# Attention b of a four-layer block: the transposes of four heads spread over three PSUM banks, and the V projection moved behind the output projection

## Chip, cores and metric

One NeuronCore of a Trainium2 chip runs the whole program. The metric is the time of one execution on the device in microseconds, over several runs; beside it stands one execution taken by the hardware profiler, whose records are read below. The five engines are called as in the profile: PE (TensorE, with PEld for its weight loads), DVE (VectorE), ACT (ScalarE), POOL (GpSimd) and SP (SyncE).

## What is computed

The input x is 16 x 256 x 128 (batch, token, channel). Four residual layers follow one another: attention a, an expert layer (FFN), attention b, and the expert layer once more. The change touches attention b only, which is, cut to what matters:

```python
x = x + attn_b(layernorm(x))          # 16 batches of 256 tokens, C = 128
def attn_b(x, w_q, w_k, w_v, w_o):    # H = 16 heads, DK = DV = 64
    q, k, v = (einsum('ntc,hdc->nhtd', x, w) for w in (w_q, w_k, w_v))
    a = einsum('nhtd,nhsd->nhts', q, k) / sqrt(64)
    a = where(t < s, -inf, a)         # causal mask
    a = softmax(a, -1)
    y = einsum('nhts,nhsd->nthd', a, v).reshape(n, t, H * DV)
    return y @ w_o
```

## The kernel before

Every engine has its own instruction list, and semaphores tie them together; the order on each engine is written out by hand. Attention b is one function `attn_b(s, u, q0, q1)` for each of PE (line 1043), ACT (494), DVE (803) and POOL (368). A stage `s` handles a batch in flight: `hb = s - 1` is the batch whose heads are being projected and scored, `fb = s - 2` the one being finished, `gb = s - 3` the one whose router logits for the second expert layer are made, and batch `s` gets its layer norm and its transposed input. Stages 1 to 3 and 16 to 18 are written out with constants (`peeled`); 4 to 15 run in hardware loops of two stages (`turns`) with register values in their waits. Each stage has four **steps** `q` = 0 to 3, and a step handles four heads, a quad.

Within a step three quads overlap. The step projects Q and K for the four heads of quad `q` and computes their scores at its end. Of the quad scored one step ago (batch `b`, quad `t`) it runs the softmax of all four heads and finishes the first two, called **new0** and **new1** here (heads 4t, 4t+1). Of the quad scored two steps ago it finishes the last two, called **old2** and **old3** (pair `pair` of batch `bb`). To finish a head means: three 128x128 transposes on PE of the normalised probabilities (`transposes`, line 1055: `pb` to a PSUM bank), a copy of them to SBUF by DVE (`pT_copy`, line 825, 128x384), and, for two heads together, the product with V on PE (`product`, line 1064) with a copy to `yT` by ACT (`y_copy`, line 518).

The softmax of a head goes round the engines: scores on PE (line 1076), mask and maximum on DVE (`maximum`, line 811), exponential on ACT (`exp`, lines 503 and 505), reciprocal on DVE (`reciprocal`, line 820), scaling on POOL (lines 376 and 378), and then the transposes.

PSUM has eight banks: 0 to 3 hold the scores of the four heads (`S_BANKS`; 1 is also `ONCE_BANK` for the odd work of a stage), 4 is `T_BANK`, 5 `QK_BANK`, 6 `OUT_BANK`, 7 `V_BANK`.

The list of PE for a step, before:

1. transposes of old2 to `T_BANK` (line 1088), Q/K projection of the first two heads to `QK_BANK` (1094; six float32r matmuls, recorded under lines 910 to 912), transposes of old3 to `T_BANK` again (1097), which wait for the copy of old2:

```python
pe.wait_ge(b_pT, bb * H + (2 * pair + 1))
transposes(bb, 2 * pair + 1, T_BANK)
```

2. V projection of the quad to `V_BANK` (six matmuls, 1101), Q/K projection of the other two heads (1105, six matmuls), which waits for ACT's copy of the first (`qk_copy`, line 512), and the output projection of two earlier pairs (1114, eight matmuls);
3. transposes of new0 to `T_BANK` (1122), odd work by step (router transposes 917 at q = 1, router logits 923 at q = 2, transposes of the next batch's input 1133 at q = 3), transposes of new1 to `S_BANKS[0]` (1136);
4. the product of the old pair to `T_BANK` (1142), which waits until the copy of new0 has emptied that bank, the product of the new pair to `QK_BANK` (1149), and the scores of four heads (1158, 1159).

DVE's list: maximum new0, copy old2, maximum new1, copy old3, reciprocal of new0, maximum of the third head, reciprocal of new1, maximum of the fourth, at q = 2 the addition to X (line 841), copies of new0 and new1, reciprocal of the third head, layer-norm work by step, reciprocal of the fourth. ACT's list: exp new0, qk_copy, exp new1, copy of V to `vb` (531), exp third, odd copies, qk_copy, exp fourth, two y_copies. POOL scales the four heads in order, has one or two small copies a stage, and in stage 13 a scatter by DMA behind each head.

## Time and profile before

| | |
|---|---|
| median of 3 runs | 921.99 us (918.3 to 922.69) |
| the profiled execution | 918.88 us, of which the span of the records 917.1 us |
| busy share of the span | PE 88%, PEld 76%, DVE 72%, ACT 60%, POOL 49% |
| mean granted TensorE clock | 0.959 |
| attention b, first to last scores | 250.8 to 783.7 us |
| one step of four heads | about 8.1 us; 64 steps |

Times in the rows further down are microseconds from the start of the span. A timeline row gives start, duration, engine, line, operation, output<-input, shape, count, and in brackets how long the engine was idle before and what released it. PE's matmuls overlap: a row of 0.28 us is followed by the next one 0.12 us later, so starts are subtracted from starts. "PE busy" counts that overlap as busy, and a short wait disappears in it.

### The profile page before, as it was taken

Reading aid. Unit: us, or ns where it says so; the run is one execution under the profiler, and the core shown is the slowest. Engines: PE = TensorE matmul, PEld = TensorE weight load, DVE = VectorE, ACT = ScalarE, POOL = GpSimd, SP = SyncE. Lnnn points to the kernel's source line nnn. Section 1 sums busy time; section 2 is a strip of 40 time slices with the busy share of each in tenths; the row PEclk is TensorE's granted clock in tenths of the full one; section 3 lists DMA queues with packets and bytes.
Section 4 is the critical chain, followed back from the end, with each engine's and each line's share of the span. In section 5 each row is a group of like instructions: output and inputs, shape, how many; then the busy total and the mean of one; then the engine's idle time right before and its main releaser. Section 6 shows DMA issues by size and latency. Waiting matters only on the chain.

```text
span 917.1 us, 24260 instructions
## 1 busy us (share of the span) xinstructions
PE 807.4 (88%) x6756; PEld 698.9 (76%) x6756; DVE 658.9 (72%) x2713; ACT 554.5 (60%) x2009; POOL 445.5 (49%) x771
## 2 busy tenths in 40 slices
PE   4887675999889999989999999969889999679992
PEld 3776564999878887878878878858768888479992
DVE  4798866666577777767777777787666776576665
ACT  2444343666577776766767767647656777346661
POOL 3333372777544444534444444424774444337762
PEclk9999885999999999999999999989999999979996
DMA  9910012133110000000000000000001000003125
GB/s 327 331 59 0 3 34 79 47 119 96 32 46 2 2 1 3 3 3 1 1 2 0 1 1 1 0 1 3 22 29 67 0 0 2 1 18 115 51 91 154
DMA packets 25937, 40.05 MB, mean 44 GB/s; under 512 B 4656, under 2 KB 17584, under 8 KB 24816
## 3 DMA queue, kind: packets, MB, share of 16 engines
q1 hardware_dynamic: 20848, 28.76, 9.7%
q0 software_dynamic: 4992, 10.27, 3.4%
q8 instruction: 29, 0.48, 0.2%
q14 instruction: 68, 0.56, 0.2%
HBM read 20.58 MB, written 18.43 MB: 43 GB/s over the span
## 4 chain that ended last, share of the span: by engine, by line
PE 66%; DVE 7%; issue 5%; POOL 2%; ACT 1%; DMA 1%; DVEq 1%; SPq 0%; ACTq 0%; POOLq 0%
PE PS L1064 9%; PE PS L1076 9%; PE PS L1024 9%; PE PS L1055 9%; PE PS L1033 9%; PE PS L1114 6%; PE PS L910 5%; PE PS L911 4%; PE PS L912 4%; DVE pT L825 3%; PE PS L1016 1%; POOL xs_dram L321 1%; POOL pb L376 1%; POOL pb L378 1%; DMA TOK<-yt_dram 1%
## 5 line engine op out<-in xcount | busy, mean ns | idle before, releaser
L376 POOL TENSOR_SCALAR pb<-pb,rib 128x128 f32<-128x128 f32 x256 | 99.7, 390 | 283.2 <-DVE rib L820 282.5
L811 DVE CUSTOM_DVE_ANT_0 PS<-PS,CST 128x128 f32<-128x128 f32 (+1 forms) x512 | 171.6, 377 | 67.8 <-PE PS L1076 59.9
L825 DVE COPY pT<-PS 128x384 f32<-128x384 f32 x256 | 140.4, 557 | 59.6 <-PE PS L1055 56.3
L503 ACT ACTIVATE pb<-PS,nbb 128x128 f32<-128x128 f32 x256 | 96.4, 376 | 108.4 <-DVE nbb L811 102.7
L1055 PE MATMUL PS<-CST,pb 128*128 128x128 f32 x768 | 133.5, 285 | 21.1 <-DVE pT L825 11.3
L477 ACT ACTIVATE yT<-PS,w1b 128x128 f32<-128x128 f32 x368 | 105.2, 368 | 67.1 <-PE PS L1024 67.1
L1055 PEld LDWEIGHTS PS<-CST,pb 128*128 128x128 f32 x768 | 85.3, 143 | 58.2 <-issue 34.2
L378 POOL TENSOR_SCALAR pb<-pb,rib 128x256 f32<-128x256 f32 x256 | 123.0, 481 | 0.0
L505 ACT ACTIVATE pb<-PS,nbb 128x256 f32<-128x256 f32 x256 | 121.9, 476 | 0.0
L337 POOL DMA_INDIRECT yt_dram<-XY x92 | 93.8, 1020 | 36.4 <-DVE XY L758 19.2
L1064 PE MATMUL PS<-pT,vb 128*64 128x256 f32 (+1 forms) x1024 | 99.2, 334 | 8.0 <-DVE pT L825 5.2
L1024 PE MATMUL PS<-pb,w1b 128*128 128x128 f32 x736 | 102.1, 283 | 0.2 <-issue 0.2
L1076 PE MATMUL PS<-qk 64*128 64x128 f32 (+1 forms) x1024 | 101.3, 337 | 0.0
L1033 PE MATMUL PS<-yT 128*128 128x128 f32 x736 | 98.9, 278 | 0.7 <-ACT yT L477 0.7
L1064 PEld LDWEIGHTS PS<-pT,vb 128*64 128x64 f32 x1024 | 63.1, 136 | 43.0 <-DVE pT L825 21.8
L1024 PEld LDWEIGHTS PS<-pb,w1b 128*128 128x128 f32 x736 | 92.8, 198 | 1.2 <-issue 0.3
L1033 PEld LDWEIGHTS PS<-yT 128*128 128x128 f32 x736 | 91.1, 195 | 1.1 <-ACT yT L477 1.1
L321 POOL DMA_INDIRECT xs_dram<-TOK,POS x64 | 66.2, 1034 | 50.5 <-DVE TE L741 34.5
L1076 PEld LDWEIGHTS PS<-qk 64*128 64x128 f32 x1024 | 72.5, 187 | 14.0 <-issue 7.0
L910 PE MATMUL PS<-xh,WQKh 128*128 128x256 f32 x256 | 78.7, 307 | 3.2 <-DVE WVBl L888 2.3
L512 ACT COPY qk<-PS 128x512 f32<-128x512 f32 x128 | 75.5, 590 | 3.7 <-PE PS L912 3.2
L811 DVE DVE_READ_ACCUMULATOR2_ANT nbb<- 128x1 f32 x512 | 72.6, 142 | 0.1
(130 smaller groups left out, 1684.0 us busy)
## 6 DMA issues: line engine op xcount, KB each, us to landing
xs_dram<-XY SPq DMA_DIRECT2D x4, 1483.5 KB, 13.7
XY<-xs_dram SPq DMA_DIRECT2D x4, 1225.5 KB, 5.9
W1S<-in_W SPq DMA_DIRECT2D x1, 2048.0 KB, 20.2
W2S<-in_W SPq DMA_DIRECT2D x4, 512.0 KB, 7.8
out_dram<-X SPq DMA_DIRECT2D x8, 256.0 KB, 4.1
yt_dram<-XY POOLq DMA_INDIRECT x92, 2.6
XY<-xs_dram SPq DMA_DIRECT2D x4, 258.0 KB, 2.9
xs_dram<-TOK,POS POOLq DMA_INDIRECT x64, 2.4
```

The costliest lines, as they stand in the source:

```text
L376: nc.gpsimd.tensor_scalar(pb[:, i, 0:P], pb[:, i, 0:P], rib[:, i, 0:1], 1.0, ALU.mult, ALU.mult)
L378: nc.gpsimd.tensor_scalar(pb[:, i, P:3 * P], pb[:, i, P:3 * P], rib[:, i, 1:2], 1.0, ALU.mult, ALU.mult).then_inc(b_p, 1)
L477: last = nc.scalar.activation(hT[:, v, c, :], PS[:, v, c * P:(c + 1) * P], ACT.Gelu, bias=w1b1[:, v, F + c:F + c + 1])
L505: nc.scalar.activation(pb[:, r, P:3 * P], PS[:, bank, P:3 * P], ACT.Exp, bias=nbb[:, r, 1:2], scale=-1.0, accum_out=rsb[:, r, 1:2]).then_i ...
L811: last = nc.vector.tensor_tensor_reduce(ps, ps, CST[:, m:m + c1 - c0], -SCALE_B, HIGHEST, ALU.add, ALU.min, nbb[:, hh % 4, c0 // P:c0 // P ...
L825: nc.vector.tensor_copy(pT[:, hh % 4, :], PS[:, bank, 0:3 * P]).then_inc(b_pT, 1)
L910: mm(ps, one_pass(lhs[0]), one_pass(rhs[0]), start=True, stop=False)
L1024: last = mm(PS[:, v, c * P:(c + 1) * P], w1b1[:, v, c * P:(c + 1) * P], xsT[:, v, :], start=True, stop=True)
L1033: last = mm(PS[:, 6 + w, 0:D], hT[:, w, c, :], w2b2[:, r, c * D:(c + 1) * D], start=c == 0, stop=c == FC - 1)
L1055: last = tr(PS[:, bank, c * P:(c + 1) * P], pb[:, hh % 4, c * P:(c + 1) * P], ident)
L1064: last = mm(PS[i * DK:(i + 1) * DK, bank, k0:M], vb[:, v if b is hb else u, c, hh * DK:(hh + 1) * DK], pT[:, hh % 4, a0:a1], start=c == 0, ...
L1076: last = mm(PS[:, S_BANKS[2 * half + i], c0:c0 + k1], qk[r, half, 0, q0:q0 + P], qk[r, half, 1, 0:k1], start=True, stop=True)
```

## The change

On PE the transposes of old2 and old3 come one behind the other at the head of the step, to `T_BANK` and `V_BANK`; the output projection comes before the V projection and the second Q/K projection; new0 goes to `S_BANKS[0]` and new1 to `T_BANK`; the old pair's product goes to `QK_BANK`, the new pair's to `T_BANK`. DVE and ACT get a new order that fits: both first maxima ahead of the first copy, the reciprocal of the third head ahead of the copies of new0 and new1, the second qk_copy right behind the third exp, the V copy behind the odd copies. No instruction is added or removed but waits; POOL's and SP's lists stay as they are.

```diff
--- before.py
+++ after.py
@@ -522,30 +522,29 @@
                     b, t = (hb, q - 1) if q >= 1 else (fb, QUADS - 1)
                     if has(b):
                         exp(b, 4 * t)
+                        exp(b, 4 * t + 1)
                     if has(hb):
                         qk_copy(n, 0)
                     if has(b):
-                        exp(b, 4 * t + 1)
+                        exp(b, 4 * t + 2)
                     if has(hb):
-                        act.wait_ge(b_v_ps, hb * QUADS + (q + 1))
-                        nc.scalar.copy(vb[:, v, :, q * M:(q + 1) * M],
-                                       PS[:, V_BANK, :].rearrange("p (t c) -> p t c", t=TPB)).then_inc(b_v, 1)
-                    if has(b):
-                        exp(b, 4 * t + 2)
+                        qk_copy(n + 1, 1)
                     if q == 1 and has(gb):
                         router_copy(gb + NB, v, ONCE_BANK)
                     if q == 3 and has(s):
                         act.wait_ge(b_xT_ps, s + 1)
                         nc.scalar.copy(one_pass(xh[:, u, :]), PS[:, ONCE_BANK, 0:M]).then_inc(b_xT, 1)
                     if has(hb):
-                        qk_copy(n + 1, 1)
+                        act.wait_ge(b_v_ps, hb * QUADS + (q + 1))
+                        nc.scalar.copy(vb[:, v, :, q * M:(q + 1) * M],
+                                       PS[:, V_BANK, :].rearrange("p (t c) -> p t c", t=TPB)).then_inc(b_v, 1)
                     if has(b):
                         exp(b, 4 * t + 3)
                     bb, pair = (hb, 2 * q - 3) if q >= 2 else (fb, 2 * q + 5)
                     if has(bb):
-                        y_copy(bb, pair, T_BANK)
+                        y_copy(bb, pair, QK_BANK)
                     if has(b):
-                        y_copy(b, 2 * t, QK_BANK)
+                        y_copy(b, 2 * t, T_BANK)
 
             peeled(attn_a, 0, 8)
             turns(act, attn_a, 8, 14)
@@ -827,31 +826,34 @@
                 for q in range(q0, q1):
                     b, t = (hb, q - 1) if q >= 1 else (fb, QUADS - 1)
                     bb, pair = (hb, 2 * q - 3) if q >= 2 else (fb, 2 * q + 5)
-                    for i in range(2):
-                        if has(b):
-                            maximum(b, 4 * t + i)
-                        if has(bb):
-                            pT_copy(bb, 2 * pair + i, T_BANK)
-                    for i in range(2):
-                        if has(b):
-                            reciprocal(b, 4 * t + i)
-                            maximum(b, 4 * t + 2 + i)
+                    if has(b):
+                        maximum(b, 4 * t)
+                        maximum(b, 4 * t + 1)
+                    if has(bb):
+                        pT_copy(bb, 2 * pair, T_BANK)
+                    if has(b):
+                        reciprocal(b, 4 * t)
+                    if has(bb):
+                        pT_copy(bb, 2 * pair + 1, V_BANK)
+                    if has(b):
+                        maximum(b, 4 * t + 2)
+                        reciprocal(b, 4 * t + 1)
+                        maximum(b, 4 * t + 3)
                     if q == 2 and has(fb):
                         dve.wait_ge(b_out_ps, fb + 1)
                         nc.vector.tensor_tensor(X[:, ds(TPB * fb, TPB), :],
                                                 PS[:, OUT_BANK, 0:TPB * D].rearrange("p (t d) -> p t d", t=TPB),
                                                 X[:, ds(TPB * fb, TPB), :], ALU.add).then_inc(b_x, 1)
                     if has(b):
-                        pT_copy(b, 4 * t, T_BANK)
-                        pT_copy(b, 4 * t + 1, S_BANKS[0])
+                        reciprocal(b, 4 * t + 2)
+                        pT_copy(b, 4 * t, S_BANKS[0])
+                        pT_copy(b, 4 * t + 1, T_BANK)
                     if q == 2 and has(gb):
                         logits(gb + NB, TPB * gb, ONCE_BANK)
                     if q == 3 and has(s):
                         dve.wait_ge(b_xT, s + 1)
                         nc.vector.tensor_tensor(one_pass(xl[:, u, :]), PS[:, ONCE_BANK, 0:M], xh[:, u, :],
                                                 ALU.subtract).then_inc(b_xl, 1)
-                    if has(b):
-                        reciprocal(b, 4 * t + 2)
                     if q == 0 and has(s):
                         if fixed(s) and s in (0, GB):
                             dve.wait_ge(gathered[s // GB], 16)
@@ -1084,25 +1086,16 @@
                     x_ = (xh[:, v, :], xl[:, v, :])
 
                     if has(bb):
-                        wait(pe, b_y, bb * NPAIR + (pair - 1))
+                        wait(pe, b_y, bb * NPAIR + pair)
                         transposes(bb, 2 * pair, T_BANK)
+                        pe.wait_ge(b_v, hb * QUADS + q if has(hb) else NB * QUADS)
+                        transposes(bb, 2 * pair + 1, V_BANK)
                     if has(hb):
                         if q == 0:
                             pe.wait_ge(b_xT, hb + 1)
                             pe.wait_ge(b_xl, hb + 1)
-                        wait(pe, b_y, n - 3)
+                        wait(pe, b_y, n - 4)
                         qk_project(2 * q, x_)
-                    if has(bb):
-                        pe.wait_ge(b_pT, bb * H + (2 * pair + 1))
-                        transposes(bb, 2 * pair + 1, T_BANK)
-                    if has(hb):
-                        wait(pe, b_v, hb * QUADS + q)
-                        for i in range(TPB):
-                            last = split(PS[:, V_BANK, i * M:(i + 1) * M], [a[:, i * P:(i + 1) * P] for a in x_],
-                                         [w_[:, q * M:(q + 1) * M] for w_ in (WVBh, WVBl)])
-                        last.then_inc(b_v_ps, 1)
-                        pe.wait_ge(b_qk, n + 1)
-                        qk_project(2 * q + 1, x_)
 
                     ob, k0, slot = (hb, 0, v) if q == 3 else (fb, 2 * q + 2, u)
                     if has(ob):
@@ -1116,10 +1109,18 @@
                                           skip_group_check=True)
                         if q == 2:
                             last.then_inc(b_out_ps, 1)
+                    if has(bb):
+                        pe.wait_ge(b_pT, bb * H + (2 * pair + 2))
+                    if has(hb):
+                        wait(pe, b_v, hb * QUADS + q)
+                        for i in range(TPB):
+                            last = split(PS[:, V_BANK, i * M:(i + 1) * M], [a[:, i * P:(i + 1) * P] for a in x_],
+                                         [w_[:, q * M:(q + 1) * M] for w_ in (WVBh, WVBl)])
+                        last.then_inc(b_v_ps, 1)
+                        pe.wait_ge(b_qk, n + 1)
+                        qk_project(2 * q + 1, x_)
                     if has(b):
-                        if has(bb):
-                            pe.wait_ge(b_pT, bb * H + (2 * pair + 2))
-                        transposes(b, 4 * t, T_BANK)
+                        transposes(b, 4 * t, S_BANKS[0])
                     if q in (1, 2, 3) and has(b):
                         pe.wait_ge(b_exp, b * H + (4 * t + 2))
                     if q == 1 and has(gb):
@@ -1133,20 +1134,17 @@
                             last = tr(PS[:, ONCE_BANK, i * P:(i + 1) * P], LN["B"]["out"][:, u, i, :], ident)
                         last.then_inc(b_xT_ps, 1)
                     if has(b):
-                        transposes(b, 4 * t + 1, S_BANKS[0])
+                        transposes(b, 4 * t + 1, T_BANK)
 
                     if has(bb):
-                        pe.wait_ge(b_pT, b * H + (4 * t + 1) if has(b) else bb * H + (2 * pair + 2))
-                        if not has(hb):
-                            pe.wait_ge(b_v, NB * QUADS)
-                        product(bb, pair, T_BANK)
-                    if has(b):
-                        pe.wait_ge(b_pT, b * H + (4 * t + 2))
                         if has(hb):
                             pe.wait_ge(b_qk, n + 2)
                         else:
-                            pe.wait_ge(b_y, b * NPAIR + (2 * t - 1))
-                        product(b, 2 * t, QK_BANK)
+                            pe.wait_ge(b_y, bb * NPAIR + (pair - 1))
+                        product(bb, pair, QK_BANK)
+                    if has(b):
+                        pe.wait_ge(b_pT, b * H + (4 * t + 2))
+                        product(b, 2 * t, T_BANK)
 
                     if has(hb):
                         if q == 1 and has(gb):
```

## Rows read from the trace of the kernel before

**Rows 1.** Busy by stretch: us; PE, PEld, DVE, ACT, POOL; granted clock, DMA, GB/s
```profile
480.00:520.00 40.00, 39.40 (x356) 33.02 (x358) 30.52 (x143) 28.68 (x106) 18.36 (x44) 1.00 0.00 0
```

**Rows 2.** The chain that ended last, in order of time, inside one step
```profile
502.16 0.57 DVE pT L825
502.73 0.04 issue
```

**Rows 3.** Timeline of PE, one step with q = 3, to the next step's start
```profile
497.67 0.55 PE L1055 MATMUL PS<-CST,pb 128*128 128x128 f32 x3
497.98 0.37 PE L910 MATMUL PS<-xh,WQKh 128*128 128x256 f32 x1
...
498.65 0.27 PE L912 MATMUL PS<-xh,WQKl 128*128 128x256 f32 x1
498.94 0.54 PE L1055 MATMUL PS<-CST,pb 128*128 128x128 f32 x3
499.24 0.37 PE L910 MATMUL PS<-WVBh,xh 128*128 128x256 f32 x1
...
500.74 1.05 PE L1114 MATMUL PS<-WO,yT 128*128 128x128 f32 x8
501.63 0.49 PE L1055 MATMUL PS<-CST,pb 128*128 128x128 f32 x3
...
502.77 1.52 PE L1064 MATMUL PS<-pT,vb 128*64 128x256 f32 x16
504.22 1.58 PE L1076 MATMUL PS<-qk 64*128 64x128 f32 x16
505.73 0.55 PE L1055 MATMUL PS<-CST,pb 128*128 128x128 f32 x3
```

**Rows 4.** Timeline: PE in an earlier step written with constants; PEld in rows 3's step
```profile
276.72 0.27 PE L912 MATMUL PS<-xh,WQKl 128*128 128x256 f32 x1
276.94 0.55 PE L1055 MATMUL PS<-CST,pb 128*128 128x128 f32 x3
...
498.94 0.31 PEld L1055 LDWEIGHTS PS<-CST,pb 128*128 128x128 f32 x3 [0.21 <-issue]
```

**Rows 5.** Timeline of DVE, the step of rows 3
```profile
497.30 0.30 DVE L811 CUSTOM_DVE_ANT_0 PS<-PS,CST 128x128 f32<-128x128 f32 x1 [1.34 <-PE PS L1076]
...
499.52 0.56 DVE L825 COPY pT<-PS 128x384 f32<-128x384 f32 x1
500.00 0.15 DVE L820 RECIPROCAL rib<-rsb 128x2 f32<-128x2 f32 x1
500.07 0.28 DVE L811 CUSTOM_DVE_ANT_0 PS<-PS,CST 128x128 f32<-128x128 f32 x1
...
500.65 0.16 DVE L820 RECIPROCAL rib<-rsb 128x2 f32<-128x2 f32 x1
...
502.16 1.10 DVE L825 COPY pT<-PS 128x384 f32<-128x384 f32 x2 [0.58 <-PE PS L1055]
...
504.62 0.15 DVE L820 RECIPROCAL rib<-rsb 128x2 f32<-128x2 f32 x1
```

**Rows 6.** Timeline of ACT, the step of rows 3
```profile
498.07 0.37 ACT L503 ACTIVATE pb<-PS,nbb 128x128 f32<-128x128 f32 x1 [1.43 <-DVE nbb L811]
...
498.96 0.59 ACT L512 COPY qk<-PS 128x512 f32<-128x512 f32 x1
499.49 0.37 ACT L503 ACTIVATE pb<-PS,nbb 128x128 f32<-128x128 f32 x1
...
500.30 0.58 ACT L531 COPY vb<-PS 128x512 f32<-128x512 f32 x1
```

**Rows 7.** Timeline of POOL, the step of rows 3 and the next one
```profile
500.35 0.38 POOL L376 TENSOR_SCALAR pb<-pb,rib 128x128 f32<-128x128 f32 x1 [3.05 <-DVE rib L820]
...
501.16 0.37 POOL L376 TENSOR_SCALAR pb<-pb,rib 128x128 f32<-128x128 f32 x1
...
505.33 0.48 POOL L378 TENSOR_SCALAR pb<-pb,rib 128x256 f32<-128x256 f32 x1
```

**Rows 8.** Timeline of PE: six transposes on end; three after an idle stretch of 5.3 us
```profile
509.69 0.96 PE L1055 MATMUL PS<-CST,pb 128*128 128x128 f32 x6
...
612.84 0.90 PE L1055 MATMUL PS<-CST,pb 128*128 128x128 f32 x3 [5.32 <-DVE pT L825]
```

**Rows 9.** Busy time by stretch, around rows 8: columns as in rows 1
```profile
612.80:613.80 1.00, 0.96 (x5) 0.96 (x6) 0.58 (x5) 1.00 (x6) 0.00 (x0) 0.50 0.00 0
509.60:510.80 1.20, 1.05 (x9) 0.65 (x7) 0.58 (x2) 1.20 (x6) 0.45 (x1) 1.00 0.00 0
```

**Rows 10.** Timeline of PE, the products of a step with q = 2
```profile
494.56 1.67 PE L1064 MATMUL PS<-pT,vb 128*64 128x256 f32 x16
```

**Rows 11.** Instructions of line 1076 (scores): ns min/median/max, first and last start
```profile
L1076 PE MATMUL PS<-qk x1024: 269/374/378, 250.8 to 783.7; 64*128 64x256 f32 x86, 64*128 64x128 f32 x85
```

**Rows 12.** Timeline of PE in stage 13, transposes of new1
```profile
651.32 0.55 PE L1055 MATMUL PS<-CST,pb 128*128 128x128 f32 x3 [1.29 <-POOL pb L378]
```

## The prediction

> **What bounds the kernel now.** I read the page first, where PE is the fullest engine, then the stretch of busy times in the middle of attention b: PE 39.40 of 40 us, the granted clock 1.00 (2.4 GHz), DVE at 30.52, ACT at 28.68, POOL at 18.36 [rows 1]. So no other engine lacks throughput there, and PE seems to have 0.6 us left. But overlapping matmuls all count as busy, and the weight loads, 33.02 us, leave room. The chain of waits shows what that hides: it runs along PE nearly everywhere, and in each step leaves it once, for a DVE copy of 0.57 us and 0.04 us of handing over [rows 2]. The timeline of PE, start minus start, gives the whole step of 8.06 us [rows 3]: transposes of old2 0.31, first Q/K projection 0.98 less 0.31 plus one spacing; then old3's transposes begin 0.29 after the last projection matmul, where twelve projection matmuls take 1.50 together, 0.12 each. So **0.17 us is a wait**, for the copy that empties the bank. Old3 0.30, V and second projection 1.50, output projection 0.89, and new0's transposes begin at 3.96 into the step. The old product begins at 5.10, which is 1.14 after new0 instead of the 0.31 for each head's transposes and the odd work. Both products take 1.45, the scores 1.51, and the next step begins.
>
> **The change, part by part.** I lay out a step after the change with t = 0 at the start of old2's transposes and take every duration from the old step.
>
> *PE up to new0.* Old2 0, old3 0.31, first projection 0.62 (0.67 and one spacing), output projection 1.41, V and second projection 2.30 to 3.80 [rows 3]. These are the same instructions; only the 0.17 is gone. New0 starts at 3.80 instead of 3.96 if four new waits are covered:
>
> - Old3 now needs `V_BANK` empty (V's copy of the step before) and its own scaling on POOL, 0.96 us sooner in the step than before (0.31 instead of 1.27). Behind it stands all of PE's queue. On POOL, the scaling of old3 ended at 505.81 before a step that began at 505.73 [rows 3, 7], so with no change it would end 0.08 into the step, well ahead of 0.31. The fourth reciprocal ended 1.51 after the copies of new0 and new1 (504.77 against 503.26, [rows 5]), with the third one, now moved ahead, in between (0.07). The copies will end at 5.48 (below), so it ends at 6.9, POOL at 7.95 (0.2 to hand over, 0.83 to scale), and old3 is wanted at 8.1 (step and 0.31). Covered by 0.1.
> - V needs old3 copied. DVE: first maximum starts 0.37 before the step as now (497.30), a maximum issues every 0.58, so the second ends at about 0.9; copy of old2 0.87 to 1.43, the next instruction 0.48 after its start [rows 5]. The reciprocal of new0 stands in DVE's list between the two copies and waits for exp new0, which starts at 0.40 as now and ends at 1.32 [rows 6]: no wait. Copy of old3 1.43 to 2.0. V wants it at 2.30. Covered by 0.2 to 0.3.
> - The second projection needs the first qk_copy. ACT's second exp comes first: 1.2 to 2.05 (0.81 from start to start), then the copy 2.05 to 2.64 [rows 6]. Wanted at 3.05. Covered.
> - New0 and new1 need POOL. Reciprocal of new0 at 1.4, POOL 1.75 to 2.56; third maximum 1.93, reciprocal of new1 at 2.5, POOL 2.85 to 3.7 (0.81 a head, [rows 7]). Wanted at 3.80 and 4.1. Covered.
>
> *Transposes on end.* Two heads' stand together now at the head of the step. Where six run on end today they take 0.96 with the clock at 1.00; three took 0.90 with the clock at 0.50 (1.2 GHz), after PE had idled for 5.3 us [rows 8, 9]. So nothing is put down for them. The Trainium skill says the opposite (TensorE: Matmul & The Clock Gate, Part 4): the higher clock does not engage for transposes, which are not counted as busy like matmuls. By that rule the twelve of a step would take 4 x 0.36 more, 86 us in all; rows 8 and 9 speak against it. 1%.
>
> *From new0 to the scores.* Old product: it no longer waits for a pT copy but for `QK_BANK`, that is for the second qk_copy: the projection's last matmul ends at 3.96, ACT is free (third exp 2.7 to 3.55, 0.77 behind the third maximum, [rows 5, 6]), copy 4.0 to 4.6, product at 4.66. Two heads' transposes end PE's work at 4.42, so 0.2 is lost, or at q = 1 to 3, with odd work between, nothing. New product: it needs both copies. New0 now follows projection matmuls, as old3 did, whose copy began 0.58 after its transposes (499.52 against 498.94); the pair took 1.10 [rows 3, 5]; with 0.06 to hand over (502.77 less 502.16 and half of the pair) the new product begins at 3.80 + 0.58 + 1.10 + 0.06 = 5.54. That is later than the old product's end (4.66 + 0.73 = 5.39) and sets the end: products done 6.27, scores 6.27 to 7.78. The step goes from 8.06 to 7.78: **0.28, of which 0.17 is the wait at old3; only 0.11 is left of the wait behind new0, since new1's copy is late next**. At q = 2 the two products took 1.67 instead of 1.52, so the new one waited 0.15 already there [rows 10]; the same sum gives 0.28.
>
> *What is moved besides.* V's block and the second projection are moved past the eight matmuls of the output projection. V's copy on ACT goes behind the third exp and the second qk_copy, ends at about 5.1 to 5.5, and pushes the fourth exp to 6.0 or 6.4, ahead of the third and fourth heads' scores, which overwrite at 7.0. The y_copies follow; old2 wants the last of them at 7.78, 1.5 after the products. The third reciprocal on DVE waits for its exp until 3.65, ahead of the copy at 4.37: nothing stands behind it yet. No DMA moves, SP's queue and POOL's list are untouched.
>
> *Bounds.* The trace shows no product behind a qk_copy and no pT copy out of `V_BANK`. For the copy: both banks read now give 0.55 (half of the pair) to 0.57, taken as it is. For the new waits together: at best zero, and everything follows PE alone, 7.42 a step (2 x 0.31, 0.79, 0.89, 1.50, 2 x 0.33 for new0 and new1, 1.45, 1.51); at worst a third exp that is one maximum and one copy late (0.58 + 0.48), below. I take the copies' chain, since each of its pieces has a row.
>
> **The sum.** Scores run from 250.8 to 783.7 us [rows 11]: 63 steps between. I count 60 of them at 0.28; the steps written with constants gain less (there old3 came 0.22 after the last projection matmul, a wait of only 0.10, [rows 4]); the four of stage 13, where new1 waits 1.29 us for POOL with scatters in its list [rows 12], gain by the earlier reciprocals or not at all, about the rest. 60 x 0.28 = 17 us. The profiled execution took 918.88 us, so 902 by its measure; the median of the runs, 921.99, is 3.1 above it, so **905 us** is forecast.
>
> **The rivals.**
>
> *The gap is no wait.* If the 0.29 before old3's transposes is the turn from float32r matmuls to transposes, it moves with them, to new0 behind the second projection, and 0.17 stays lost: 60 x 0.11 = 7 us, 915. For it: the weight loads' idle time there is put down to no engine [rows 4]. Against: the gap is 0.22 where waits are constants and the copy ends earlier [rows 3, 4], so it follows the copy. 13%.
>
> *All waits on copies go.* With a bank for each head PE would run through: 7.42 a step, 0.64 x 60 = 38 us, 884. For it: PE is fullest, and DVE has a quarter to spare [rows 1]. Against: the new product needs new1's data, not its bank, and two copies take 1.10 whatever bank they read. 6%. The Trainium skill states it as a rule (Perfetto Trace Analysis, Optimizing Tensor Performance): independent matmul groups should rotate through PSUM banks, so that evacuation of one overlaps the matmuls of the next. By that rule it would be this case; here a bank is only half of what is waited for.
>
> *Slower: the old product behind qk_copy.* The bank that the old product now needs is emptied by ACT behind three exps, and the third exp hangs on DVE's third maximum, which stands behind the copy of old3 and the reciprocal that waits for exp new0. If it comes 1.06 late, the third exp ends at 4.6, qk_copy at 5.2, and both products follow from 5.3 (1.45): scores 6.75, step 8.27, 0.21 x 60 = 13 us, 935. It decides once the old product begins after 5.10, that is with qk_copy over 0.4 late. For it: DVE's and ACT's lists are in step with no slack of a whole instruction. Against: ACT idles 0.45 ahead of that copy, above. 8%.
>
> *The wait moves.* One of the tight covers fails by about what is won (old3 waiting for POOL by 0.2 to 0.4, or V for old3's copy): 0, 922. 8%.
>
> **How the numbers follow.** The forecast has 64%, with its own range of 898 to 911 (0.18 to 0.40 a step). The range takes in the first rival and some better and worse cases: **893 to 920**. Left out are the second, the third, the clock's 1% and about half of the last, 2 in 10. A difference under 0.5% (917.4 to 926.6) cannot be told from none here. Faster: 64, 10 of the first rival's 13, 6: 0.80. Same: 3 and 7: 0.10. Slower: 8, 1 of the last and the 1 of the clock: 0.10.
>
> **What would show it.** Right: steps of 7.7 to 7.85 us; old3's transposes 0.31 behind old2's; no gap ahead of new0; the old product 0.85 behind new0's start and a short idle time of the weight loads ahead of the new product, put down to the pT copy. Wrong: a gap of 0.17 ahead of new0 (first rival); the old product later than 5.10 with `qk` as its releaser (third); old3 waiting for POOL at the head of steps with q = 0 or 1 (fourth).

## The result and the profile after

The changed kernel takes 899.73 us (median of 8 runs, 897.46 to 901.11) where the kernel before takes 922.04 on the same chip (918.3 to 925.43): a ratio of 0.9759, 95% interval 0.9737 to 0.9781. The profiled execution took 899.51 us with a span of 897.7, against 918.88 and 917.1 before.

The page's first part (busy time and share of the span) and the chain that ended last, by engine, in the changed kernel:

```profile
PE 799.5 (89%) x6756; PEld 699.8 (78%) x6756; DVE 645.3 (72%) x2713; ACT 553.4 (62%) x2009; POOL 443.5 (49%) x771
...
PE 67%; DVE 5%; issue 4%; POOL 3%; ACT 1%; DMA 1%; DVEq 1%; ACTq 0%; SPq 0%; POOLq 0%
```

The counts are those of before and so is DVE's share; PE's share is up from 88% to 89% and that of its weight loads from 76% to 78%, since the span is shorter by 19.4.

The same stretch in the middle of attention b as in [rows 1], with the same columns, in the changed kernel:

```profile
480.00:520.00 40.00, 39.98 (x374) 34.21 (x375) 30.69 (x147) 30.28 (x113) 19.95 (x47) 1.00 0.00 1
```

PE was busy for 39.40 us of 40 and is now for 39.98. The granted clock is still 1.00 (2.4 GHz). The timeline of PE in a step with q = 3, from 491.97, and the next one with q = 0, from 499.69 (the line numbers have moved: 1057 are the transposes, 1066 the products, 1078 the scores, 1107 the output projection, 912 to 914 the float32r projections):

```profile
491.97 0.87 PE L1057 MATMUL PS<-CST,pb 128*128 128x128 f32 x6
...
493.39 1.05 PE L1107 MATMUL PS<-WO,yT 128*128 128x128 f32 x8
...
495.57 0.28 PE L914 MATMUL PS<-xh,WQKl 128*128 128x256 f32 x1
495.69 0.49 PE L1057 MATMUL PS<-CST,pb 128*128 128x128 f32 x3
496.01 0.38 PE L1134 MATMUL PS<-CST,lnA 128*128 128x128 f32 x2
496.23 0.49 PE L1057 MATMUL PS<-CST,pb 128*128 128x128 f32 x3
496.65 1.59 PE L1066 MATMUL PS<-pT,vb 128*64 128x256 f32 x16
498.17 1.58 PE L1078 MATMUL PS<-qk 64*128 64x128 f32 x16
499.69 0.88 PE L1057 MATMUL PS<-CST,pb 128*128 128x128 f32 x6
...
501.12 1.05 PE L1107 MATMUL PS<-WO,yT 128*128 128x128 f32 x8
501.93 0.36 PE L912 MATMUL PS<-WVBh,xh 128*128 128x256 f32 x1
...
503.43 0.82 PE L1057 MATMUL PS<-CST,pb 128*128 128x128 f32 x6
504.27 1.64 PE L1066 MATMUL PS<-pT,vb 128*64 128x256 f32 x16
505.83 1.58 PE L1078 MATMUL PS<-qk 64*128 64x128 f32 x16
```

Against [rows 3]: the q = 3 step takes 7.72 us instead of 8.06. The last projection matmul is followed by new0's transposes after 0.12, its own spacing; the 0.29 that stood in front of old3 has not moved there. New0 begins 3.72 into the step (3.96 before), the products 0.96 behind it (1.14 before). The q = 0 step takes 7.66.

The chain of waits through the end of the q = 0 step, in order of time, answers to [rows 2]:

```profile
503.47 0.12 PE PS L914
503.59 0.66 PE PS L1057 x6
504.25 0.02 issue
504.27 1.64 PE PS L1066 x16
505.90 1.51 PE PS L1078 x16
```

It no longer leaves PE for a DVE copy; in the q = 3 step all of its pieces are PE's. On the page of the profile the chain's share of PE went from 66% to 67% and DVE's from 7% to 5%. What is left of waits shows in the idle time of the weight loads, ahead of the products of these two steps:

```profile
496.65 1.35 PEld L1066 LDWEIGHTS PS<-pT,vb 128*64 128x64 f32 x16 [0.17 <-ACT qk L512]
...
504.26 1.40 PEld L1066 LDWEIGHTS PS<-pT,vb 128*64 128x64 f32 x16 [0.26 <-ACT qk L512]
```

The 0.17 is no wait (it stands in the same place as `issue` in a kernel below in which nothing is waited for); at q = 0 some 0.1 is left, for the second qk_copy, and 0.04 within the products, which take 1.56 there (504.27 to 505.83) and 1.52 at q = 3. DVE, ACT and POOL in the q = 3 step, beside [rows 5 to 7]:

```profile
493.39 0.55 DVE L824 COPY pT<-PS 128x384 f32<-128x384 f32 x1
...
496.21 1.10 DVE L824 COPY pT<-PS 128x384 f32<-128x384 f32 x2 [0.48 <-PE PS L1057]
```

```profile
493.96 0.60 ACT L512 COPY qk<-PS 128x512 f32<-128x512 f32 x1
...
495.89 0.59 ACT L512 COPY qk<-PS 128x512 f32<-128x512 f32 x1 [0.35 <-PE PS L914]
```

```profile
494.02 0.48 POOL L378 TENSOR_SCALAR pb<-pb,rib 128x256 f32<-128x256 f32 x1
...
495.16 0.48 POOL L378 TENSOR_SCALAR pb<-pb,rib 128x256 f32<-128x256 f32 x1
```

Old3's copy ends at 493.94, 1.97 into the step; the first qk_copy at 2.59; POOL has new0 done at 2.53 and new1 at 3.67. The pair of copies ends at 497.31, or 5.34.

Where the 19.4 us between the two profiled executions come from: the scores run from 254.1 to 765.3 us instead of 250.8 to 783.7 [rows 11], so attention b is 21.7 us shorter, 0.34 for each of 63 steps on average; it begins 3.3 us later, behind layers that the change does not touch (mean granted clock 0.90 instead of 0.92 in the first 244 us), and what stands behind it takes 132.4 instead of 133.4. By kind of step, start of scores to start of scores, in the commonest lengths: q = 0 from 8.06 to 7.65 (seven of the 15 are longer in both kernels, one by 10 us), q = 1 from 8.06 to 8.25 down to 7.72 to 7.81, q = 2 from 8.21 to 7.90, q = 3 from 8.06 to 7.72.

### The profile page after: what moved, and what is told of

The parts are those of the page before. It is cut to its first block, busy times and chain, and to the rows that moved or that the text cites. A ratio compares the mean times of both kernels' runs of the same rounds, so it can differ in the third digit from the quotient of the medians.

```text
span 897.7 us, 24303 instructions
## 1 busy us (share of the span) xinstructions
PE 799.5 (89%) x6756; PEld 699.8 (78%) x6756; DVE 645.3 (72%) x2713; ACT 553.4 (62%) x2009; POOL 443.5 (49%) x771
## 4 chain that ended last, share of the span: by engine, by line
PE 67%; DVE 5%; issue 4%; POOL 3%; ACT 1%; DMA 1%; DVEq 1%; ACTq 0%; SPq 0%; POOLq 0%
PE PS L1066 10%; PE PS L1057 9%; PE PS L1078 9%; PE PS L1026 9%; PE PS L1035 8%; PE PS L1107 5%; PE PS L912 5%; PE PS L913 5%; PE PS L914 5%; PE PS L1018 1%; POOL xs_dram L321 1%; DVE pT L824 1%; POOL pb L378 1%; PE PS L925 1%; POOL pb L376 1%
## 5 line engine op out<-in xcount | busy, mean ns | idle before, releaser
L376 POOL TENSOR_SCALAR pb<-pb,rib 128x128 f32<-128x128 f32 x256 | 96.3, 376 | 262.0 <-DVE rib L819 261.5
L810 DVE CUSTOM_DVE_ANT_0 PS<-PS,CST 128x128 f32<-128x128 f32 (+1 forms) x512 | 169.2, 383 | 65.5 <-PE PS L1078 58.8
L1057 PE MATMUL PS<-CST,pb 128*128 128x128 f32 x768 | 117.9, 280 | 5.6 <-POOL pb L378 3.7
L1066 PE MATMUL PS<-pT,vb 128*64 128x256 f32 (+1 forms) x1024 | 103.1, 339 | 1.1 <-DVE pT L824 0.8
```

The lines of the kernel that those rows point to most:

```text
L376: nc.gpsimd.tensor_scalar(pb[:, i, 0:P], pb[:, i, 0:P], rib[:, i, 0:1], 1.0, ALU.mult, ALU.mult)
L810: last = nc.vector.tensor_tensor_reduce(ps, ps, CST[:, m:m + c1 - c0], -SCALE_B, HIGHEST, ALU.add, ALU.min, nbb[:, hh % 4, c0 // P:c0 // P ...
L1057: last = tr(PS[:, bank, c * P:(c + 1) * P], pb[:, hh % 4, c * P:(c + 1) * P], ident)
L1066: last = mm(PS[i * DK:(i + 1) * DK, bank, k0:M], vb[:, v if b is hb else u, c, hh * DK:(hh + 1) * DK], pT[:, hh % 4, a0:a1], start=c == 0, ...
```

## The experiments

The theory under test: the time is won at two places of PE's list, the wait ahead of old3 and the wait ahead of the new product; no instruction fell away. The new orders of DVE and ACT win nothing by themselves and are there so that no new wait takes the place of the old one. The rivals: the gap ahead of old3 was no wait; one of the places gave it all; the order of ACT's or DVE's list is what made the gain.

**The second half undone.** The changed kernel with the banks of new0, new1 and of the two products as before.

```diff
-                        transposes(b, 4 * t, S_BANKS[0])
+                        transposes(b, 4 * t, T_BANK)
...
-                        transposes(b, 4 * t + 1, T_BANK)
+                        transposes(b, 4 * t + 1, S_BANKS[0])
...
-                        product(bb, pair, QK_BANK)
+                        product(bb, pair, T_BANK)
...
-                        product(b, 2 * t, T_BANK)
+                        product(b, 2 * t, QK_BANK)
```

> The changed kernel with its second half as it was: new0 to T_BANK, new1 to S_BANKS[0], the old product to T_BANK (it waits for the copy of new0), the new product to QK_BANK. The head of the step (two banks for the old heads, V behind the output projection) stays. If the second half carries a part of the gain (theory): new0's transposes stay at 3.74 into the step, the old product starts at 4.87 instead of 4.58 (q = 0) or 4.68 (q = 1 to 3), both products take 1.45, step 7.83 instead of 7.66 to 7.72 and 7.90: 0.1 to 0.17 a step, 6 to 10 us, about 907 us. If the head alone made the gain (rival): 900 us. If the banks of the second half made all of it: 915 us or more.

907.01 us, ratio 0.983 (0.9789 to 0.9872), as expected. Steps of 7.82 at q = 0 and 3, 7.82 to 8.0 at q = 1 and 7.9 to 8.0 at q = 2. The idle time of the weight loads, by line and what ended it (us in total, times, longest):

```profile
PEld PS L1066 <- DVE pT L824: 23.6, 61, 1.0
```

So the products wait for a pT copy again. Of the 0.41 at q = 0 the first half gives 0.24 and the second 0.17; at q = 3 it is 0.24 and 0.10.

**V and the second projection ahead of the output projection.** The block of lines from the wait for old3's copy to the second projection is moved in front of the output projection; all else is the changed kernel.

```diff
+                    if has(bb):
+                        pe.wait_ge(b_pT, bb * H + (2 * pair + 2))
+                    if has(hb):
...
+                        qk_project(2 * q + 1, x_)
                     ob, k0, slot = (hb, 0, v) if q == 3 else (fb, 2 * q + 2, u)
```

> The changed kernel with V and the second Q/K projection ahead of the output projection again, all else as changed. Theory: V now wants V_BANK at 1.43 into the step, while the copy of old3 ends at 2.0, so PE idles 0.55 to 0.6 there in every step and new0's transposes start at 4.3 instead of 3.74; the old product no longer waits for the qk_copy, so 0.1 to 0.2 comes back: step about 8.1 to 8.25, 25 to 33 us slower than the changed kernel, 925 to 933 us, no faster than the kernel before. Rival (the place of V is worth nothing, the two banks alone are the gain): 900 to 904 us.

945.27 us, ratio 1.0256 (1.0212 to 1.03), dearer than expected. Steps of 8.35 to 8.7. The waits on PE, columns as above, and one step of its timeline:

```profile
PE PS L912 <- DVE pT L824: 41.6, 58, 6.2
```

```profile
508.35 0.39 PE L912 MATMUL PS<-WVBh,xh 128*128 128x256 f32 x1 [0.45 <-DVE pT L824]
```

The changed kernel has 11.7 in 6 times of such waits. V begins 2.03 after the step's start at 506.32, just behind the copy of old3; one spacing behind the last projection matmul would have been 1.43. So 0.60 is lost from start to start (the row's 0.45 counts only the time in which no matmul was left running), and 0.08 more, since the output projection takes 0.89 where transposes follow it. Together 0.68, and the step, one with q = 2, is 8.62 against 7.90 in the changed kernel. The output projection is thus what covers that copy: with two banks for the transposes PE still waits for the data's way through DVE, if no other work stands between.

**DVE's order as before.** At the head of the step copy of old2 behind the first maximum, copy of old3 behind the second, then the reciprocals.

```diff
-                        maximum(b, 4 * t)
-                        maximum(b, 4 * t + 1)
-                    if has(bb):
-                        pT_copy(bb, 2 * pair, T_BANK)
...
+                    for i in range(2):
+                        if has(b):
+                            maximum(b, 4 * t + i)
+                        if has(bb):
+                            pT_copy(bb, 2 * pair + i, (T_BANK, V_BANK)[i])
+                    for i in range(2):
+                        if has(b):
+                            reciprocal(b, 4 * t + i)
+                            maximum(b, 4 * t + 2 + i)
```

> The changed kernel with DVE's old order of maxima, copies and reciprocals in the first part of the step (maximum, copy, maximum, copy, reciprocal, maximum, reciprocal, maximum), banks and the rest as changed. Theory: the reciprocals of new0 and new1 come 0.7 and 0.4 later, POOL has new1 at 4.25 instead of 3.67, so its transposes wait by 0.2 at q = 0 and less where odd work covers it; the copy of old3 ends at 2.25, just when V wants it. 3 to 12 us slower than the changed kernel, 903 to 912 us. Rival (DVE's order is not what the gain needs): 900 us.

920.92 us, ratio 0.9996 (0.9975 to 1.0017): the whole gain is gone, far outside what I had expected. The waits of the weight loads and the place of one of them:

```profile
PEld PS L908 <- ACT qk L512: 18.0, 59, 1.6
```

```profile
495.88 0.19 PEld L908 LDWEIGHTS PS<-xh,WQKh 128*128 128x128 f32 x1 [0.24 <-ACT qk L512]
```

ACT in the same step:

```profile
494.44 0.37 ACT L503 ACTIVATE pb<-PS,nbb 128x128 f32<-128x128 f32 x1 [0.51 <-DVE nbb L810]
...
495.24 0.58 ACT L512 COPY qk<-PS 128x512 f32<-128x512 f32 x1
```

The step starts at 492.61. The maximum of new1 now stands behind the copy of old2, so the exp of new1 starts at 1.83 (1.20 in the changed kernel), the first qk_copy behind it at 2.63 instead of 1.99, and the second projection waits for it, 59 times in all.

**ACT's order as before, too.** The kernel above with the first qk_copy ahead of the exp of new1.

```diff
                         exp(b, 4 * t)
-                        exp(b, 4 * t + 1)
                     if has(hb):
                         qk_copy(n, 0)
                     if has(b):
+                        exp(b, 4 * t + 1)
                         exp(b, 4 * t + 2)
```

> The changed kernel with DVE's old order at the head of the step (as in e3_dve_order) and, besides, ACT's old order there: exp of new0, first qk_copy, exp of new1. If e3 lost its gain because the first qk_copy stood behind an exp of new1 that came late, the second projection no longer waits: steps of 7.7 to 7.9 us, 902 to 910, and the idle time of PE put down to qk L512 ahead of the second projection (15.0 us in e3) falls under 4. If DVE's order costs the time by itself, through the reciprocals and so POOL (new0 and new1 scaled later), the same 8.0 to 8.2 us a step and 917 to 922, with PE waiting for pb at the transposes of new0 or new1.

906.49 us, ratio 0.9844 (0.9818 to 0.987). The wait for the first qk_copy is gone (1.0 us in 2 times is left), so of the 21 us lost above some 14 were that copy's. The other 7 stay: the weight loads wait 17.2 us for POOL at the transposes of new0 and new1 (11.4 in the changed kernel). With DVE's old order the reciprocals come later, and new1 is scaled late. So the banks and PE's new order, with the old order of DVE and ACT at the head of the step, keep some 15 of the 22 us; what lost everything was DVE's old order beside ACT's new one.

The third rival, that the new lists of DVE and ACT alone made the gain, has no run of its own (the new lists with the old banks). The trace of before speaks against it: ahead of the copy of old2, as ahead of the copies of new0 and new1 [rows 5], DVE stood idle until PE had done the transposes (123 such waits from 250 us on, nearly two a step). No other order of its list could have brought these two copies forward, and they are what PE waited for. DVE in the step of [rows 3]:

```profile
498.26 0.56 DVE L825 COPY pT<-PS 128x384 f32<-128x384 f32 x1 [0.22 <-PE PS L1055]
```

**The second qk_copy late.** On ACT, behind the V copy and the fourth exp.

```diff
-                    if has(hb):
-                        qk_copy(n + 1, 1)
                     if q == 1 and has(gb):
...
                     if has(b):
                         exp(b, 4 * t + 3)
+                    if has(hb):
+                        qk_copy(n + 1, 1)
```

> The changed kernel with ACT's second qk_copy moved behind the V copy and the fourth exp. This is the mechanism of the slower rival of the prediction, made certain: the old product waits for QK_BANK. Theory: fourth exp 3.95 to 4.75 behind the V copy at 3.4 to 3.95, qk_copy 4.75 to 5.35, old product at 5.4 instead of 4.6 to 4.68, and both products follow: step 0.72 to 0.8 longer, 43 to 48 us, 943 to 948 us, slower than the kernel before by 21 to 26. If the old product's place does not set the end of the step: under 910 us.

983.22 us, ratio 1.0675 (1.0624 to 1.0726): the mechanism expected, at well over its price. PE, then a piece of the chain of waits in that step:

```profile
519.88 1.52 PE L1066 MATMUL PS<-pT,vb 128*64 128x256 f32 x16 [1.98 <-ACT qk L512]
```

```profile
517.94 0.12 ACT vb L537
...
518.42 0.47 ACT pb L503 x2
518.89 0.46 ACT pb L505 x2
519.35 0.48 ACT qk L512
```

About half of the steps with q = 0 and 2, which have no odd copy on ACT, take 8.35; what makes the others longer is not shown. At q = 1 and 3 the odd copy, the V copy and the exp stand one behind the other ahead of the qk_copy; the odd copy waits for transposes that PE issues between new0 and new1, and the step is mostly 9.6 to 9.8, at q = 1 up to 10.9.

**The second half alone.** The kernel before, with the banks and waits of the change for new0, new1 and the two products, and nothing else (the reverse of the first diff above).

> The kernel before with the second half of the change alone: new0 to S_BANKS[0], new1 to T_BANK, the old product to QK_BANK behind the second qk_copy, the new product to T_BANK; PE's head of the step, DVE's and ACT's order as before. Theory: new0 stays at 3.96; at q = 0 POOL has new1 at 4.32 only, its copy ends at 5.6, the new product begins at 5.66, step 7.9 instead of 8.06; at q = 1 to 3 the copies end at 5.6 as well: 0.1 to 0.16 a step, 6 to 10 us, about 913 us. Rival (the second half is worth nothing without the new order): 920 to 922 us.

930.84 us, ratio 1.0087 (1.0055 to 1.012): slower, where I had expected a gain. At q = 0 the step is 7.88, the gain that was expected; at q = 1 and 3 it is 8.5 to 8.75 mostly. PE and ACT in a step with q = 3:

```profile
509.74 1.52 PE L1064 MATMUL PS<-pT,vb 128*64 128x256 f32 x16 [0.62 <-ACT qk L512]
```

```profile
508.83 0.37 ACT L539 CAST xh<-PS 128x256 fp32r<-128x256 f32 x1 [0.64 <-PE PS L1133]
509.10 0.59 ACT L512 COPY qk<-PS 128x512 f32<-128x512 f32 x1
```

ACT idles for 0.64 us in front of the odd copy, whose input PE transposes late; the second qk_copy, which has been ready, stands behind it, and the old product behind that.

**The second half alone, qk_copy ahead of the odd copies.** The kernel above and one move on ACT:

```diff
+                    if has(hb):
+                        qk_copy(n + 1, 1)
                     if q == 1 and has(gb):
                         router_copy(gb + NB, v, ONCE_BANK)
...
-                    if has(hb):
-                        qk_copy(n + 1, 1)
```

> The kernel before with the second half of the change alone (as in e5_second_half_only) and ACT's second qk_copy ahead of the copies of the odd work. If e5 was slower because the old product waited for that qk_copy behind the odd copy at q = 1 and q = 3, these steps fall from 8.6 to about 7.9 and the second half gives its 0.16 a step: 911 to 916. If something else made e5 slow there (the V copy ahead of the third exp, the order of the banks), it stays above 925.

913.67 us, ratio 0.9931 (0.9909 to 0.9953). The steps with q = 1 and 3 are down to 7.8 to 8.1 from 8.5 to 8.75. One instruction's place on ACT is worth 1.6% here, some 14 us, and turns a loss of 0.9% into a gain of 0.7%.

**Is there more?** Three versions aim at what is left. The first has both new heads' transposes ahead of the second projection, the old product into `V_BANK`, the V copy first among ACT's late copies and the reciprocal of new1 ahead of the third maximum.

```diff
                         last.then_inc(b_v_ps, 1)
-                        pe.wait_ge(b_qk, n + 1)
-                        qk_project(2 * q + 1, x_)
...
                         transposes(b, 4 * t + 1, T_BANK)
+                    if has(hb):
+                        pe.wait_ge(b_qk, n + 1)
+                        qk_project(2 * q + 1, x_)
...
-                        product(bb, pair, QK_BANK)
+                        product(bb, pair, V_BANK)
```

> The changed kernel, carried on: new0 and new1 are transposed ahead of the second Q/K projection, the old product goes to V_BANK (emptied by a V copy that ACT now makes ahead of the odd copies and the second qk_copy), and the reciprocal of new1 comes ahead of the third maximum. Theory: the copies of new0 and new1 lie under the second projection, the old product no longer waits for the qk_copy, and PE runs through but for one more turn from transposes to projection matmuls (0.08): step 7.5 instead of 7.66 at q = 0, about 7.65 instead of 7.72 at q = 1 and 3, 7.8 instead of 7.9 at q = 2: 0.06 to 0.16 a step, 4 to 9 us, 891 to 896 us. Rival (PE is already the bound, the rest of the step is its own work): 898 to 904 us.

902.34 us, ratio 0.9791 (0.9767 to 0.9815): no gain over the changed kernel. Most steps with q = 0, 2 and 3 fall by 0.06 to 0.13, but seven of the 16 with q = 1 rise from 7.80 to 8.07. The chain of waits in one of these runs from the reciprocal of new1 over the third maximum and its exp to the V copy, which ends at 444.63, 4.93 after the step's start, and the old product behind it. The changed kernel once more, beside it:

> The changed kernel once more, for comparison on the same chip: 898 to 901 us.

899.1 us, ratio 0.976 (0.9735 to 0.9785).

The second version puts new0 alone between V and the second projection, with the old product in `V_BANK` and the V copy ahead of the second qk_copy; DVE's order is that of the change.

```diff
+                    if has(b):
+                        transposes(b, 4 * t, S_BANKS[0])
+                    if has(hb):
                         pe.wait_ge(b_qk, n + 1)
                         qk_project(2 * q + 1, x_)
-                    if has(b):
-                        transposes(b, 4 * t, S_BANKS[0])
...
-                        product(bb, pair, QK_BANK)
+                        product(bb, pair, V_BANK)
```

> The changed kernel with new0's transposes between V and the second projection (in the profile of the changed kernel POOL has new0 2.5 us into the step, and they would begin at 3.0), the old product into V_BANK, so that it waits for V's copy and no longer for the second qk_copy, and V's copy ahead of that qk_copy on ACT. What is left of the waits ahead of the two products (0.2 to 0.25 a step) goes, and one more turn between transposes and float32r matmuls comes in (about 0.08, estimated from the spacing of 0.20 against 0.12): 0.12 to 0.25 a step, 885 to 893. If PE alone bounds the step already, or a cover breaks (new1 for POOL, V's copy behind the third exp), no gain: 897 to 905.

895.28 us, ratio 0.9735 (0.971 to 0.976), short of what was hoped. The weight loads ahead of products, scores and the next step:

```profile
506.86 1.35 PEld L1067 LDWEIGHTS PS<-pT,vb 128*64 128x64 f32 x16 [0.17 <-issue]
508.38 1.18 PEld L1079 LDWEIGHTS PS<-qk 64*128 64x128 f32 x16 [0.17 <-issue]
509.89 0.64 PEld L1058 LDWEIGHTS PS<-CST,pb 128*128 128x128 f32 x6 [0.33 <-POOL pb L378]
```

No wait for a copy is left; the 0.33 ahead of the next step is there in every kernel, whatever it is put down to. And yet only q = 0 became shorter, 7.51; q = 1 to 3 take 7.73 to 7.80, 7.92 and 7.73, as in the changed kernel. So these three kinds of step had already been bound by PE alone, in this order of its list. Another order can take less: in the first version, where the second projection stands between the last transposes and the products, q = 3 takes 7.65. Its products begin 0.20 behind the last projection matmul, no idle time of the weight loads is shown ahead of them, and they take 1.45 up to the scores instead of 1.52:

```profile
492.15 1.52 PE L1067 MATMUL PS<-pT,vb 128*64 128x256 f32 x16
493.60 1.58 PE L1079 MATMUL PS<-qk 64*128 64x128 f32 x16
```

The third keeps new0 there at q = 0 and puts it back behind the second projection elsewhere, to save a turn between transposes and float32r matmuls.

```diff
-                    if has(hb):
+                    if has(hb) and q:
+                        pe.wait_ge(b_qk, n + 1)
+                        qk_project(2 * q + 1, x_)
+                    if has(b):
+                        transposes(b, 4 * t, S_BANKS[0])
+                    if has(hb) and not q:
                         pe.wait_ge(b_qk, n + 1)
                         qk_project(2 * q + 1, x_)
```

> As e9_new0_between, but new0's transposes stand between V and the second projection at q = 0 alone; at q = 1 to 3 they stay behind the second projection, which saves the extra turn between transposes and float32r matmuls (0.08 a step, 0.20 against 0.12 in the spacings of e9's trace), while the old product waits for V's copy in place of the second qk_copy in every step. If PE alone bounds the step now, q = 0 stays at 7.51 and the others fall from 7.73, 7.92 and 7.73 to about 7.65, 7.84 and 7.65: some 45 steps at 0.08, 889 to 893. If the pair of pT copies behind new0 and new1 is what ends last there, the new product waits for it again, the steps stay as in the changed kernel, and the time is 894 to 898.

897.6 us, ratio 0.9724 (0.9698 to 0.9751); steps of 7.51, 7.80, 7.90 and 7.72. The saving at q = 1 to 3 did not come. The changed kernel on the same chip, beside the same runs of the kernel before:

> The changed kernel once more, on the same chip and beside the same runs as e10_between_at_q0: 898 to 901, a ratio of 0.974 to 0.978 to the kernel before. It is there so that a difference of 2 to 8 us between the two can be told.

899.88 us, ratio 0.9764 (0.9738 to 0.979). The two versions with 7.51 at q = 0 are ahead by what their steps say, 15 times 0.14 or some 2 us, but the intervals overlap, so that is not told apart from nothing by the times. The stretch from first to last scores, one profiled execution each, agrees with it: 508.4 and 509.4 us in the two, 511.2, 512.4 and 512.6 in three of the changed kernel.

## Why the prediction was right, and where not

The forecast was 905 us with 893 to 920; 899.7 came out. The direction and both places of the gain held, and it was 22 us where 17 had been summed: 0.34 a step in the mean of 63 instead of 0.28 in 60.

*The wait ahead of old3 was a wait.* Nothing of it stands ahead of new0 (0.12), so the first rival is out.

*PE up to new0: mis-sized.* Put at 3.80, measured 3.72 to 3.74. The term is the output projection: 0.89 was taken from a place where transposes follow it; where V follows it takes 0.81 (501.12 to 501.93). With the 0.17 that makes 0.22 to 0.24, which the first experiment shows alone.

*From new0 to the scores: right sum, one wrong limit.* For this part 0.11 was forecast; 0.10 was won at q = 3 and 0.17 to 0.19 at q = 0. That the two agree at q = 3 is luck, as another limit holds there. The old product begins at 4.68 (forecast 4.66) at q = 3 and 4.58 at q = 0. But the new product was to wait for the pair of copies until 5.54, 0.06 behind their end; they end at 5.34 at q = 3 instead of 5.48, since new0 is earlier by 0.08 and DVE takes it 0.52 and not 0.58 behind the transposes. The old product ends at about 5.44 (half of 1.52 behind 4.68), so the new one waits for nothing. The short idle time ahead of the new product, put down to the pT copy, that should have shown is not there: what little is left at q = 0 is put down to qk. At q = 2 the 1.67 of [rows 10] held a wait of 0.08 and not of 0.15, since the same row is 1.59 without a wait (496.65).

*All waits on copies go: half true.* Its price was wrong rather than its mechanism. The 7.42 of PE alone left out the odd work (0.22 at q = 3, 496.01 to 496.23) and 0.07 of the products, which take 1.52 when they follow transposes without a wait. That gives 7.71 for q = 3, and 7.72 was measured; without odd work 7.49, and 7.51 was measured in the kernel without waits. Two more deviations cancel in this sum: the output projection takes 0.81 and not 0.89, and the last three transposes take 0.42 up to the products (496.23 to 496.65) and not 0.33. Had all that been laid out step by step, it would have been seen that 0.35 was all that q = 3 could give in this order of PE's list. The rule of the Trainium skill on banks (Perfetto Trace Analysis, Optimizing Tensor Performance), that work on one bank should go on while another is emptied, came out better for these steps than the prediction had it. Two experiments bound it: the same banks gave nothing (0.9996) with DVE's old order beside ACT's new one, and those of the second half a loss (1.0087) with one ACT copy in its old place.

*The covers* (what had to be ready before PE wanted it). Old3 for POOL, put at 0.1: the fourth head's scaling ends at 499.75 in the step from 491.97, and old3's transposes begin about 0.3 after 499.69; it held, by some 0.2, since the fourth reciprocal came at 6.58 and not at 6.9. V for old3's copy: 1.97 against 2.23 (2.0 against 2.30 forecast). First qk_copy: 2.59 against some 3.0 (2.64 against 3.05). POOL: 2.53 and 3.67 (2.56 and 3.7). These last three came within 0.07 of the forecast. What the prediction did not say is that these are held by the new order of the two maxima: with the old one, and ACT's order new, the qk_copy comes late by enough to lose it all; with ACT's order old as well, new1 is still late and some 7 us go.

*Transposes on end cost nothing.* Six take 0.87 to 0.88 with the clock at 1.00. The Trainium skill's rule that the higher clock does not engage for transposes (TensorE: Matmul & The Clock Gate, Part 4) is not borne out here: they run between matmuls, and the stretch shows no fall.

*The slower rival.* It did not come, but its place was rightly named: with the second qk_copy behind one to three instructions more, the old product waits 0.6 to 2.0 and the kernel is at 931 to 983. It was priced at 935.

*Stage 13.* It was left open whether its four steps gain; they went from 9.33, 9.26, 9.38 and 9.27 to 8.32, 8.90, 9.16 and 8.49, 2.4 of the 21.7 us. New1's longest wait for POOL fell from 1.29 [rows 12] to 0.73, by the earlier reciprocals, as one of the two cases named. POOL waited for the third head's reciprocal in each of these steps before, by 0.26 to 0.59; now it runs nearly without a pause, at 2.1 a head with the scatter. But old3's cover of 0.1 does not hold there: its transposes wait for POOL, as the last rival had it:

```profile
680.98 0.37 POOL L376 TENSOR_SCALAR pb<-pb,rib 128x128 f32<-128x128 f32 x1 [0.59 <-DVE rib L820]
```

```profile
643.96 0.55 PE L1057 MATMUL PS<-CST,pb 128*128 128x128 f32 x3 [0.29 <-POOL pb L378]
...
657.67 0.55 PE L1057 MATMUL PS<-CST,pb 128*128 128x128 f32 x3 [0.73 <-POOL pb L378]
```

The first row is from the kernel before, the other two are old3 (q = 1) and new1 (q = 2) in the changed kernel.

## What to carry to other kernels

A bank of its own takes away a wait only as far as the lists of the other engines fit the new order of the producer's: here the same banks gave 0.9759, 0.9844 or 0.9996 of the time, and those of the second half alone 0.9931 or 1.0087, by the place of a few instructions on DVE and ACT. When a wait moves from one engine to another, write down for each new wait which instruction stands in front of the releaser and what that one waits for; an odd copy with a late input in front of a ready one was the costliest place here (931 and 983 us). And lay out what the bounding engine takes alone for each kind of step, odd work included, before pricing how much the waits can give.

## What the runs showed of the hardware that was not expected

The products' 16 matmuls take 1.45 from their start to that of the scores when PE has waited in front of them (502.77 to 504.22 in [rows 3]; 1.45 again in the kernel with the second half alone, from 509.74) and 1.52 when they follow transposes at once (496.65 to 498.17). Behind projection matmuls they take 1.45 too, without a wait that shows (492.15 to 493.60). So the length taken from behind the wait was too short by 0.07 here. Why it differs is not shown. Likewise a block is measured with what follows it: 0.89 or 0.81 for the same output projection.

One more turn between transposes and float32r matmuls cost nothing that shows: q = 3 takes 7.73 with it and 7.71 to 7.72 without, though the first float32r matmul stands 0.20 ahead of the second instead of 0.12. The estimate of 0.08 a turn was wrong.
